# Fourier layers of a four-layer network: the second pair's forward transform and polar form moved ahead of the first pair's mixing, the first pair's last mixing moved between the second pair's steps

**Trace summary.** The page is one execution under the profiler, slowest core; times in us unless marked ns, Lnnn a source line. Parts: engine busy times, 40 slices in busy tenths (PEclk is TensorE's granted clock), DMA queues, the critical chain, the costliest instruction groups (busy, mean ns, idle before and its releaser), DMA issues. The chain is left out here.

```text
span 2424.4 us, 64894 instructions; the slowest of 8 cores (2397.7 to 2424.4 us)
## 1 busy us (share of the span) xinstructions
PE 2001.8 (83%) x26816; PEld 1402.8 (58%) x26816; DVE 1780.5 (73%) x3637; ACT 1413.0 (58%) x1977; POOL 651.2 (27%) x1558
## 2 busy tenths in 40 slices
PE   2899999999999998767675898879898978785767
PEld 2898999999999953656363332333332322274645
DVE  4777777777777366554765999999999998665554
ACT  3777777777777421255232777776767776435423
POOL 4777777777777323000000000000000000000000
PEclk9999999999999999787687999999999999987878
DMA  9988888888988616630513000121221317662142
GB/s 284 270 261 250 263 263 254 252 259 256 256 258 263 188 51 262 204 105 14 169 40 120 1 35 9 61 85 59 68 84 48 105 36 230 227 186 105 41 143 105
DMA packets 149029, 373.92 MB, mean 154 GB/s; under 512 B 14208, under 2 KB 27264, under 8 KB 144768
## 3 DMA queue, kind: packets, MB, share of 16 engines
q1 hardware_dynamic: 141824, 357.19, 47.1%
q10 hardware_dynamic: 6912, 12.59, 1.3%
HBM read 306.37 MB, written 63.36 MB: 153 GB/s over the span
## 5 line engine op out<-in xcount | busy, mean ns | idle before, releaser
L348 ACT ACTIVATE stat_y<-stat_conv_ps,stat_rstd 128x384 f32<-128x384 f32 x512 | 493.9, 969 | 208.8 <-PE stat_conv_ps L373 197.4
L373 PE MATMUL stat_conv_ps<-stat_patches,held 128*64 128x64 f32 x12288 | 494.9, 225 | 31.5 <-issue 27.6
L373 PEld LDWEIGHTS stat_conv_ps<-stat_patches,held 128*64 128x64 f32 x12288 | 473.8, 140 | 38.9 <-issue 34.3
L390 PE MATMUL stat_gram_ps<-stat_y 128*64 128x193 f32 x2048 | 420.3, 329 | 3.6 <-issue 3.1
L391 PE MATMUL stat_gram_ps<-stat_y 128*64 128x129 f32 x2048 | 371.1, 275 | 0.2
L504 DVE BATCH_NORM_STATS2 stat_raw<-stat_patches 128x6 f32<-128x192 f32 x1024 | 290.1, 346 | 29.1 <-DMA stat_patches<-patches 28.7
L323 POOL TENSOR_TENSOR stat_rstd<-stat_var,stat_half 64x4 f32<-64x4 f32 x256 | 305.3, 1193 | 18.2
L530 DVE TENSOR_SCALAR stat_patches<-stat_patches,stat_group 128x384 f32<-128x384 f32 x768 | 304.7, 453 | 0.0
L392 PE MATMUL stat_gram_ps<-stat_y 128*64 128x65 f32 x2048 | 287.1, 221 | 5.6 <-issue 5.5
L392 PEld LDWEIGHTS stat_gram_ps<-stat_y 128*64 128x64 f32 x2048 | 253.6, 137 | 5.0 <-issue 5.0
L390 PEld LDWEIGHTS stat_gram_ps<-stat_y 128*64 128x64 f32 x2048 | 240.6, 138 | 5.9 <-issue 5.4
(11 more groups left out here) (349 smaller groups left out, 4114.1 us busy)
## 6 DMA issues: line engine op xcount, KB each, us to landing
stat_patches<-patches SPq DMA_DIRECT2D x512, 384.0 KB, 4.6
held<-after SPq DMA_DIRECT2D x20, 768.0 KB, 7.7
held<-after SPq DMA_DIRECT2D x5, 3072.0 KB, 13.9
f_again<-after SPq DMA_DIRECT2D x16, 768.0 KB, 5.7
after<-wkv_h ACTq DMA_DIRECT2D x48, 256.0 KB, 2.0
wkv_h_again<-after SPq DMA_DIRECT2D x14, 768.0 KB, 8.1
held<-L_toeplitz SPq DMA_DIRECT2D x1, 6144.0 KB, 24.3
held<-x SPq DMA_DIRECT2D x3, 2048.0 KB, 17.3
```

Source lines behind the costliest of these rows:

```text
L348: act.activation(to, of, ACT.Identity, scale=deviations(s, j)).then_inc(read_act, 1)
L373: ins = pe.matmul(conv_ps[64 * image:64 * image + 64, b % BANKS, PATCHES * c:PATCHES * (c + 1)], toeplitz[:, CHUNK * (s % CHUNKS) + GROUP ...
L390: pe.matmul(bank[0:64, 0:CH + 1], here[:, 0:B3], here, start=first, stop=final, skip_group_check=True)
```

**Old kernel.**

| | us |
|---|---|
| three runs | 2419.85, 2420.73, 2481.9 |
| their median | 2420.73 |
| the profiled execution's own time | 2426.22 |
| span of its slowest core (core 3) | 2424.4 |
| spans of the other cores | 2397.7 to 2414.9 |

**Computes.**

```python
def _forward(x, ...):                                # x: group-normalised
    x1 = _c1x1(x, conv1_w)                           # 192 -> 48 channels
    x_0, x_05, x_1 = x1[:, :16], x1[:, 16:32], x1[:, 32:48]
    Fre = _frft2d(x_05.astype(C64), 0.5)             # fractional Fourier transform
    mag, pha = jnp.abs(Fre), jnp.angle(Fre)
    mag_out = _c1x1(_c3x3(mag * mask1, mag_s_w, mag_s_b) * mask1
                    + _c1x1(mag * mask2, mag_f_w, mag_f_b) * mask2, mag_w, mag_b)
    pha_out = _c1x1(pha, pha_w, pha_b)
    Fre_out = jax.lax.complex(mag_out * jnp.cos(pha_out), mag_out * jnp.sin(pha_out))
    ifrft = jnp.abs(_frft2d(Fre_out, -0.5))
    fre = jnp.fft.rfft2(x_1)
    fm, fp = jnp.abs(fre), jnp.angle(fre)
    mo, po = _c1x1(fm, conv_1_w, conv_1_b), _c1x1(fp, conv_1_w, conv_1_b)
    x_1o = jnp.fft.irfft2(jax.lax.complex(mo * jnp.cos(po), mo * jnp.sin(po)), s=(H, W))
    x_0o = _c1x1(x_0, conv_0_w, conv_0_b)
    return _c1x1(jnp.concatenate([x_0o, ifrft, x_1o], axis=1), conv2_w)   # 48 -> 192
```

**Change tried.** TensorE's program in both Fourier layers becomes forward(0), conv1(1), **forward(1)**, mixing(0), inverse(0), mixing(1), inverse(1), final(1). Pair 1's forward transform and polar form need planes of their own while pair 0's are still in use; they take the tile `x`, whose normalised rows are used up once conv1(1) has read them (`fields`, `half_ways`, `polars`, `mixed_in`). polar is split into functions by step (`squares`, `moduli`, `inverses`, `angles`, `other_moduli` on ScalarE; `square_sums`, `half_angles`, `tangents`, `turn_angles`, `place_angles`, `mask_moduli` on VectorE), and those of pair 1 stand between the steps of mixing(0) and inverse(0).

The eight pieces of final(0) are split into `final_turn` (the transpositions) and `final_products`. Four pieces (`AHEAD`) stand between the turned groups of mixing(1), the fifth behind its "fourier" mixings, the sixth behind its "turned_s" transpositions, the last two between the steps of inverse(1). The two rings' lists and the counts of `lut` and `calc` are written out in the new order. The two loads of pair 1's rows into `x` move from before final(0)'s first store to behind its fifth and its seventh. No operation is added or removed apart from semaphore increments and waits.

The core of the diff:

```diff
+    AHEAD = 4
+    for j in range(AHEAD):
+        ACT_ORDER += [(0, "final", 1), (1, "turned", 2)]
+        fields = (field, x[:, 0:2, 2048:4096].rearrange("p r (c h) -> p r c h", c=MIX))
+        half_ways = (half_way[:, :, :], x[:, 2, :].rearrange("p (a n) -> p a n", n=256))
...
-            sp.wait_ge(act_made, act_ring.end(pairs - 1, "conv1"))
-            for half in range(2):
-                piece = slice(2048 * half, 2048 * half + 2048)
-                sp.dma_start(x[:, :, piece], src[order[1], :, :, piece]).then_inc(back_in[half], 16)
...
                     if i == 0 and j + 2 < 8:
                         load_again(j + 2)
+                    if i == 0 and j == 4:
+                        sp.wait_ge(act_made, act_ring.end(1, "turned"))
+                        load_back(0)
+                    if i == 0 and j == 6:
+                        sp.wait_ge(vec_made, vec_ring.end(1, "magnitude"))
+                        load_back(1)
...
+                for n, plane in enumerate((p0[:, 0:G], p0[:, G:MIX], p3[:, 0:G], p2[:, 0:G], p3[:, G:MIX])):
+                    if i and n < AHEAD:
+                        final_turn(i - 1, n)
+                    if n == 0:
+                        pe.wait_ge(calc, calculated(i, 12))
+                        pe.wait_ge(lut, looked_up(i, 8))
                     for half in range(2):
                         turn(i, "turned", 2 * n + half, plane, half)
+                    if i and n < AHEAD:
+                        final_products(i - 1, n)
...
+                if i:
+                    final_turn(i - 1, AHEAD)
+                    final_products(i - 1, AHEAD)
+                pe.wait_ge(calc, calculated(i, 16))
                 for half in range(2):
                     turn(i, "turned_s", half, w2[:, G:MIX], half)
+                if i:
+                    final_turn(i - 1, AHEAD + 1)
+                    final_products(i - 1, AHEAD + 1)
...
+                    if i and step == 1:
+                        final_turn(i - 1, AHEAD + 2)
+                        final_turn(i - 1, AHEAD + 3)
+                    if i and step in (1, 2):
+                        final_products(i - 1, AHEAD + 1 + step)
...
+            forward(1)
             mixing(0)
             inverse(0)
-            forward(1)
-            final(0)
             mixing(1)
             inverse(1)
-            final(1)
+            last_final(1)
```

More of the change, by code:

```diff
@@ new lines, in final_products @@
+            def final_products(i, j):
+                pe.wait_ge(act_free, act_ring.after(i, "final", j + 1))
+                turned = cat_t[:, 512 * j:512 * j + 512].rearrange("p (a i n) -> p i a n", a=4, i=2)
+                for t in range(TILES):
+                    banks = vec_ring.to_write_two(i, "final", 6 * j + 2 * t)
+                    for k, rows in enumerate(HALVES):
+                        for h, to in enumerate(HALVES):
+                            image, o = divmod(2 * t + h, 3)
+                            at = CH * k + 64 * o
+                            ins = pe.matmul(banks[to, k, 0:256], conv2[rows, at:at + 64], turned[rows, image], start=True, stop=True)
+                        ins.then_inc(vec_made, 1)
@@ L1062, in final, with last_final @@
+            def last_final(i):
                 for j in range(9):
                     if j < 8:
[L1064 to L1079 removed]
```

369 lines of the change are left out of this document (214 added, 155 removed).

**After the run.** Run time went down by 1.7%.

The changed kernel takes 2379.7 us (median of four runs) and the kernel before, on the same chip, 2420.6: a ratio of 0.983 with a 95% interval of 0.981 to 0.985, a gain of 41 us where 53 were forecast (2367.4). That is within 2%, which had a chance of 0.44 in the forecast. The forecast's ratio, 0.978, lies just outside the first interval and at the lower edge of the second. In one execution of each kernel the cores of one die ran at a lower clock and took longer (2539.4 and 2481.9 us), and the ratio is taken without these two.

What follows compares the result with a forecast made beforehand. VectorE's crowded stretch was taken as the bound, with holes around it. Removing 74.3 and 69.8 us, less delays, left 28.2 and 25.1, together 53.3 us: 2367.4 us against the 2420.7 median, range 2348 to 2398.

Steps and rivals of the forecast that it cites:

- Slow clock spreads: Rival: gaps keep TensorE at 1.2 GHz through mixing(1) and inverse(1); both layers 31 us slower, 2452 us; chance 0.06.
- polar doesn't hide: Rival: mixing(0) and inverse(0) grow by polar's full VectorE work, 25 us; gain 24 us, 2396 us; chance 0.09.
- rival of slow products and late rows: Rival: final(0)'s folded-in products run at 1.2 GHz and rows come late; gain 29 us, 2392 us; chance 0.20.
- a sign against itself: In mixing(1) and inverse(1): forecast wrong if VectorE waits for rows at pieces five to eight too.
- term (b): In mixing(0): pair 1's squares, 3.71 us, stand ahead of ScalarE's ten turned readings; +2.5 us.
- (a): Ahead of mixing(0): forward(1) now runs there, so mixing(0) begins later; +4.6 us.
- pieces five to eight: final(0) in mixing(1) and inverse(1): pieces five and six +7.0 us, seven and eight +6.2 us.
- (c): In mixing(0): pair 1's square root, logarithm, exponential and tangent steps fill holes of ScalarE and VectorE; +0.5 us.
- (d): In inverse(0): pair 1's turn_angles and place_angles, 8.2 us, stand ahead of VectorE's readings, which catch up; +2.9 us.
- The four pieces: final(0) at mixing(1)'s start: convolution delayed by two-buffer row rounds; +21.1 us first layer, +19.7 second.
- rows never late: Rival: in mixing(1) turned stretch costs +14 us, last terms at lower bounds; gain 75 us, 2346 us; chance 0.05.
- Loads: In inverse(1): sixth store queues behind 3072 KB of pair 1's rows, so piece eight's rows wait; +1.5 us.

Runs made afterwards that it cites:

- e5_polar_only: Changed kernel with final(0) whole between inverse(0) and mixing(1), pair 1's forward transform and polar form still early; 2432.4 us, 0.996 of the kernel before.
- e4_squares: Changed kernel with pair 1's squares on ScalarE behind pair 0's ten turned readings, not ahead of them; 2377.8 us, 0.981 of the kernel before.
- e7_angles: Changed kernel with pair 1's place_angles and mask_moduli behind real_reads(0), its moduli copy behind last_moduli(0); 2396.5 us, 0.981 of the kernel before.
- e1_rows: Changed kernel with four residual-row buffers in place of two, so loads are issued earlier; 2353.3 us, 0.971 of the kernel before.
- the second profile: The changed kernel itself measured again, unaltered, beside the kernel before on one chip; 2377.5 us, 0.980 [0.978, 0.982].
- e2_back: Changed kernel with the 3072 KB load of pair 1's first rows issued behind piece eight's row load; 2371.6 us, 0.978 of the kernel before.
- c3_rows_squares: Changed kernel with four row buffers, pair 1's squares behind the turned readings, and earlier forward(1) readings; 2350.6 us, 0.968 of the kernel before.

**Why the prediction came out as it did.**

*What held.* The mechanism in the main: VectorE's crowded stretch goes into the holes of the stretches around it, nothing is left of it, and what is paid back is paid at the places named. The late rows are those of pieces three and four (at 14.5 and 23.0 us, forecast 18 and 24), the convolution comes 26.6 us behind cat(0), cat(0) to cat(1) is 92.5 and 89.6 us (forecast 92 and 90), and the granted clock in mixing(1) and inverse(1), 0.78 to 0.91, is above 0.75. "Slow clock spreads" and "polar doesn't hide" fell, and of the rival of slow products and late rows (29 us of gain) the late rows are true and the clock only behind each wait: 0.66 us of transposing become 1.11. (By the Trainium skill, TensorE: Matmul & The Clock Gate, section HAM oscillation — how this bites in real kernels, short bursts cut by waits fall back to the lower clock. In this stretch the traces agree, 0.78 with the waits and 0.90 without them; over mixing(1) as a whole it did not decide.) One more thing fell differently: VectorE's wait for rows at piece eight, which the forecast named as a sign against itself, is there in the first layer.

*What was incomplete from the start.* The stretch between cat(0) and mixing(1) was called VectorE's, and the row buffers' round beside it was not weighed, though it alone holds final(0) at 57.5 us (`e5_polar_only`). The sum is not wrong for it, since the change moves both at once and the rows are priced anew inside mixing(1); for either part alone it would have been.

*The step that failed: from the terms to the time.* The forecast (53.3 us as written, 52.9 with its terms added rightly) is 8 us above the 44.9 of the mean core, in two halves. The first is core 3 before: the page shows the slowest core, and its two layers were 4.1 us longer than the mean core's, 1.9 and 0.6 of them between cat(0) and mixing(1). The second is in the terms, which come out 4 us too favourable against the mean core after, term (b) above all. That core 3 agrees with the forecast (28.0 and 25.4 us) is luck in part: in the first layer 1.7 us too many on the terms (a) and (b) are nearly cancelled by 1.2 us less up to the sine, in the second by pieces five to eight, +11.5 us where 14.7 were forecast. The rest, from 44.9 to 41 us, is within the uncertainty of the time (41 us in the first measurement, 49 in the second).

*Term (b) was mis-sized.* Pair 1's squares ahead of the turned readings were put at +2.5 us, in the hope that the readings catch up. They cost 5.3 (`e4_squares`), and no reading catches up: the first phase reading stands 12 us behind the first turned one before and after. Term (a) was 4.6 and measured 3.8; (c) and (d) were 3.4 together and measured 3.6 and 4.4, (d) alone 3.3 to 4.1 (`e7_angles`). cat(0) is 12.5 and 13.9 us late where 10.3 were forecast.

*The four pieces: a right sum of two wrong parts.* +21.1 us was 14 with the rows in time and 7 for late rows. `e1_rows` shows 10.2 and 10 to 11. With the rows there, four pieces at 3.65 us need 2 us more to the convolution (16.7 in all) and not 6. And the rows come in two different rounds: on core 3 of the changed kernel it is 3.6 us from store to load and 5.1 from there to the sum for piece three, 6.1 and 6.7 for piece four, where 4.8 + 5.6 us were taken from the earlier trace rows for both; TensorE drops to 1.2 GHz in the pauses besides. So "rows never late", which had a chance of 0.05 and a gain of 75 us, is no outcome of this change, but it prices the next one well: `e1_rows` gives 70 us.

*Loads.* +1.5 us with one cause was forecast; it is 4.4 us in the first layer (3.7 in the second profile) and 0.5 in the second (stretch to cat(1) in the changed kernel less that of `e1_rows`), and in the first layer there are two causes. The prediction left out that a row load also waits for a statistic. Pieces five to eight with it were put at +14.7 and are +15.8 and +11.8.

**What to carry to other kernels.**

Two steps that cover each other are one move: here either alone gave 10 us or cost 22, both gave over 40. Work folded into another stage runs at that stage's pace, so ask what it needs from memory: two row buffers that cost VectorE 2.8 us of waits in a 60 us stretch cost 10 us in one of 27, and a tile that was free at that point paid for two more. Sum the terms on the mean core, not on the slowest one that the page shows. A busy engine is not shown to be the limit until its work is taken away. And where a wait has several conditions, remove all of them before saying that one of them costs nothing.

**What the hardware did that I had not expected.**

In the profiled execution of the changed kernel cores 6 and 7 had for about 120 us, between 1009 and 1173 us, a granted clock of 0.81, neither full nor half; no other core had it. One half of the convolution took 6.84 us on core 6 and 5.75 us on core 3:

```profile
1075.71 6.84 PE L1093 MATMUL f_vec_ps<-f_spatial,f_spatial_in 128*128 128x128 f32 x50
```

In `e2_back` it was cores 4 and 5, in `c3_rows_squares` cores 0 and 1, again two neighbours and again in the first Fourier layer, for 120 to 140 us; the profiles of the other ten experiments and of the kernel before had none. TensorE was at 1.2 GHz for 321 to 347 us of the execution in the kernel before, for 239 to 260 us in the changed one and for 218 to 237 us with four buffers (cores 0 to 5), with the same work. No term of my sum had this; what it is worth by itself I did not measure.
